# One fp32 product for the scores of the first 128 queries, in an attention and mixture-of-experts kernel

### Which function is being tuned?

```python
xn = _layernorm(x, axis=-1)
x = x + attention(xn) + ffn(xn)

# attention: 16 heads of size 64, keys and values from a latent of rank 128
latent_kv = x @ w_kv_down
k, v = split(latent_kv @ w_kv_up)
q = x @ w_q
att = einsum('bqhd,bkhd->bhqk', q, k) * 64 ** -0.5
att = where(causal, att, -inf); att = softmax(att, axis=-1)
y = einsum('bhqk,bkhd->bqhd', att, v) @ w_out

# ffn: 8 experts with the best 2 of each token, and a shared expert
out = sum over experts of where(chosen, mlp_e(x) * wmean_e, 0) + mlp_shared(x)
```

### What does the change do?

A buffer `qk0` holds fp32 copies of the query and the key of the first 128 tokens of a batch, for both heads; there is one buffer, not two in turn. ACT makes each of these copies (128 x 128, from PSUM) just ahead of the copy that it made before. It first waits until the first part of the scores of the period before is done (`p_S` at 6 i - 4), since these scores read the buffer. In the scores, tile 0 is made by one fp32 matmul for each head over 128 keys, after waits for the two copies; its three fp32r products over 256 keys are gone. Tiles 1 to 3 stay. `p_S` counts as before. Nothing else is changed.

```diff
+        qk0 = sb("qk0", [128, 2, 128])
...
                     for h in range(2):
                         w.wait_ge(*released(kind, i, 2 * j + h))
-                    for t, at, n in (((0, 0, 256), (1, 256, 256)), ((2, 0, 384),), ((3, 0, 512),))[j]:
+                    if j == 0:
+                        w.wait_ge(a_q0, i + 1)
+                        w.wait_ge(a_k0, i + 1)
+                        for h in range(2):
+                            r = slice(64 * h, 64 * h + 64)
+                            e.matmul(bank(kind, i, h)[:, 0:128], qk0[r, 1, :], qk0[r, 0, :], start=True, stop=True)
+                    for t, at, n in (((1, 256, 256),), ((2, 0, 384),), ((3, 0, 512),))[j]:
                         q = slice(128 * t, 128 * t + 128)
...
-                                if t and first is None:
+                                if first is None:
                                     done.then_inc(p_S, 1)
...
                     if i >= 2:
                         w.wait_ge(p_S, 6 * (i - 1))
+                    if i:
+                        w.wait_ge(p_S, 6 * i - 4)
+                    copy(qk0[:, 1, :], bank(kind, i, j)[:, 0:128]).then_inc(a_q0, 1)
                     copy(qk[:, i % 2, 0, 1, :], bank(kind, i, j)[:, :]).then_inc(a_q, 1)
                 elif kind == "key" and lag == 0:
                     w.wait_ge(p_k, i + 1)
                     if i >= 2:
                         w.wait_ge(p_S, 6 * (i - 1))
+                    if i:
+                        w.wait_ge(p_S, 6 * i - 4)
+                    e.activation(qk0[:, 0, :], bank(kind, i, j)[:, 0:128], ACT.Copy, scale=0.125).then_inc(a_k0, 1)
                     e.activation(qk[:, i % 2, 0, 0, :], bank(kind, i, j)[:, :], ACT.Copy, scale=0.125).then_inc(a_k, 1)
```

More of the change, by code:

```diff
@@ L335, in attention_moe_kernel @@
                                         "wo"))
-        a_wm, a_bt, a_tanh, a_hh, a_ys, a_iota = (
-            new_sem("a_" + n) for n in ("wm", "bt", "tanh", "hh", "ys", "iota"))
+        a_wm, a_bt, a_tanh, a_hh, a_ys, a_iota, a_q0, a_k0 = (
+            new_sem("a_" + n) for n in ("wm", "bt", "tanh", "hh", "ys", "iota", "q0", "k0"))
         v_cst, v_wlo, v_st, v_mv, v_xn, v_xtl, v_lg, v_ro, v_tot, v_sel, v_tk, v_lat, v_q, v_k = (
```

### What does the profiler show before the change?

One profiled execution on the slowest core, in us unless ns is written; L12 is line 12 of the kernel. 1 busy time (PEld: TensorE's weight loads), 2 busy tenths in 40 slices (PEclk: granted clock), 3 DMA queues, 4 the chain that ended last, 5 costly groups with the idle time before them and its releaser, 6 DMA issues.

```text
span 985.6 us, 20126 instructions
## 1 busy us (share of the span) xinstructions
PE 945.7 (96%) x7136; PEld 757.6 (77%) x7136; DVE 688.7 (70%) x2000; ACT 651.0 (66%) x1802; POOL 350.4 (36%) x349
## 2 busy tenths in 40 slices
PE   5679998999999999999999999999999999999998
PEld 4456776678788788887878888888878778777776
DVE  5779699585666666756576665756566686888884
ACT  3746666676766657667676766677666775677771
POOL 0231113454233253432534424344221445444441
PEclk9799999899999999999999999999999999999999
DMA  6497423463245354454343552537534442533321
GB/s 195 162 310 251 164 91 132 166 198 106 80 128 168 111 158 154 133 179 151 119 162 117 194 183 92 177 119 193 160 109 141 140 129 81 175 114 107 117 86 44
DMA packets 66002, 142.76 MB, mean 145 GB/s; under 512 B 7856, under 2 KB 40880, under 8 KB 64112
## 3 DMA queue, kind: packets, MB, share of 16 engines
q1 hardware_dynamic: 52896, 91.77, 28.4%
q0 software_dynamic: 12432, 49.29, 16.0%
q10 hardware_dynamic: 576, 0.42, 0.1%
HBM read 104.76 MB, written 36.70 MB: 144 GB/s over the span
## 4 chain that ended last, share of the span: by engine, by line
PE 83%; issue 7%; DVE 4%; DMA 3%; POOL 2%; ACT 1%; SPq 0%; POOLq 0%; DVEq 0%
PE PS L673 15%; PE PS L674 14%; PE PS L675 13%; PE PS L715 13%; PE PS L706 13%; PE PS L696 12%; DMA xr<-in_w_moe 2%; PE PS L823 2%; POOL hh L1363 1%; DVE acc L991 1%; DMA xs<-xs_scratch 1%; DVE pp L1250 1%; PE PS L721 1%; POOL rstd L1355 1%; DVE acc L1167 0%
## 5 line engine op out<-in xcount | busy, mean ns | idle before, releaser
L930 ACT ACTIVATE pp<-pp,nmax 128x128 f32<-128x128 f32 (+3 forms) x512 | 280.7, 551 | 93.9 <-DVE nmax L1250 93.9
L1250 DVE CUSTOM_DVE_ANT_0 pp<-PS,maskw 128x128 f32<-128x128 f32 (+3 forms) x512 | 215.2, 483 | 6.0 <-PE PS L696 4.7
L1411 POOL TENSOR_TENSOR yy<-yf,yy 128x512 fp32r<-128x512 f32 x63 | 81.5, 1294 | 278.4 <-ACT yy L864 277.9
L706 PE MATMUL PS<-ident,pp 128*128 128x128 f32 x1280 | 165.0, 275 | 0.1
L696 PE MATMUL PS<-qk 64*128 64x256 f32 (+2 forms) x1536 | 146.9, 337 | 14.6 <-issue 8.4
L706 PEld LDWEIGHTS PS<-ident,pp 128*128 128x128 f32 x1280 | 141.0, 140 | 14.9 <-issue 9.8
L715 PE MATMUL PS<-pt,vv 128*64 128x512 f32 (+3 forms) x1024 | 152.0, 439 | 0.0
L696 PEld LDWEIGHTS PS<-qk 64*128 64x128 f32 x1536 | 114.8, 191 | 30.1 <-issue 16.1
L715 PEld LDWEIGHTS PS<-pt,vv 128*64 128x64 f32 x1024 | 67.8, 136 | 90.4 <-issue 74.5
L864 ACT ACTIVATE pt<-PS 128x384 f32<-128x384 f32 (+1 forms) x215 | 108.6, 512 | 3.1 <-PE PS L706 3.1
L1256 DVE COPY pt<-PS 128x384 f32<-128x384 f32 x169 | 99.1, 591 | 12.8 <-PE PS L706 12.8
(11 more groups left out here) (168 smaller groups left out, 2039.3 us busy)
## 6 DMA issues: line engine op xcount, KB each, us to landing
rb<-rr_scratch SPq DMA_DIRECT2D x128, 128.0 KB
wr<-wm_scratch SPq DMA_DIRECT2D x16, 768.0 KB, 5.6
y_scratch<-acc SPq DMA_DIRECT2D x39, 256.0 KB
acc<-in_x SPq DMA_DIRECT2D x15, 512.0 KB, 5.5
wm_scratch<-hh SPq DMA_DIRECT2D x10, 768.0 KB, 4.0
xs_scratch<-wr SPq DMA_DIRECT2D x7, 1024.0 KB, 5.1
xs<-xs_scratch SPq DMA_DIRECT2D x7, 1024.0 KB, 4.8
xn_scratch<-acc SPq DMA_DIRECT2D x8, 512.0 KB, 3.1
```

What stands on the lines that cost most here:

```text
L706: done = e.transpose(o, pp[:, i % 4, P_AT[t] + 128 * kt:P_AT[t] + 128 * kt + 128], ident[:, :])
L930: e.activation(scores, scores, ACT.Exp, scale=-1.0, bias=nmax[:, b, t:t + 1], accum_out=rs[:, i % 4, 2 * t + h:2 * t + h + 1]).then_inc(a_ ...
L1250: e.tensor_tensor_reduce(pp[:, b, P_AT[t]:P_AT[t] + n], g[:, at:at + n], maskw[:, 512 - n:512], -1.0, 3e38, ALU.add, ALU.min, accum_out=nm ...
L1411: e.tensor_tensor(yy[:, i % 2, 1, :], yf[:, :], f32(yy[:, i % 2, 0, :]), ALU.subtract).then_inc(g_yl, 1)
```

### What were the times without the change?

| | us |
|---|---|
| median of 3 runs | 988.93 (988.71 to 989.89) |
| the profiled execution | 987.46 |
| its span | 985.6 |
| PE busy | 945.7 (96%) |
| DVE busy | 688.7 (70%) |
| ACT busy | 651.0 (66%) |
| POOL busy | 350.4 (36%) |

### What was expected?

PE was taken to bound the kernel from about 202 us. 42 of 52 blocks saving 0.124 us each made 5.2, less 0.3 and 0.1 for ACT: 4.8 us saved, 984.1 us forecast, range 981.0 to 988.6.

### What happened to the run time?

Change in run time: -0.68%.

| | us |
|---|---|
| changed kernel, median of 6 runs | 982.47 (981.12 to 984.76) |
| kernel before beside it, median of 6 | 989.21 (988.61 to 990.26) |
| ratio, 95% interval | 0.9932 (0.9921 to 0.9943) |
| the profiled execution of the changed kernel | 984.76, span 982.9 |

The changed kernel was timed twice more beside others: 0.9946 (0.9933 to 0.9958) and 0.9948 (0.9935 to 0.9962), where 0.9942 to 0.992 and 0.993 to 0.9946 had been expected. The mean of the three ratios is 0.9942: 5.7 us faster; the first value is the largest gain of the three. The forecast was 984.1 and 4.8 us; the direction, the range and the place of the gain were right.

The account below looks back on a forecast made before the run.

Parts of the forecast that it names:

- The bound and where it begins: PE sets the time from about 202 us; 52 of 64 score blocks, periods 12 to 63, lie behind that point.
- Removed on PE: In each score block, tile 0's six fp32r matmuls go: three steps of 0.117, 0.351 us.
- Added on PE: In each score block, two fp32 steps of 128 columns cost 0.227 us, leaving a gain of 0.124.
- Rival 3: Score blocks on PE: passes in strict order make three steps, 0.33 us, gain 0.02; 988.5 us; chance 0.09 with rival 5.
- ACT's copies: Two small PSUM copies a period on ACT, 0.25 us each (0.38 upper end), cost 0.3 late and 0.1 early.
- six such blocks: Odd blocks 49, 51, 57, 59, 61, 63, where the key's low half is tight: 0.05 us lost each, 0.3 together.
- The waits: ACT's new wait and PE's two are implied by existing ones: cost 0; a binding wait would cost a block 0.17.
- What is late next: The bank for the score block's third part holds back ten of 52 blocks, which gain nothing; 42 x 0.124 remains.
- the five that waited: Blocks, the first at 351.91 us, already waiting 0.17 us for a DVE copy freeing the third part's bank: no gain.
- the five with no slack: Blocks like that at 570.55 us, where PE would newly wait about 0.124 us for the third part's bank: no gain.
- The early part: Before 202 us PE doesn't bound: no gain; four blocks wait for the key's low half, 0.1 us lost.
- The sum: Whole kernel: 42 x 0.124 = 5.2 us saved, less 0.3 and 0.1 for ACT: 4.8 us, giving 984.1 us.

Follow-up runs that it names:

- fp32_twice: The changed kernel with each fp32 product of tile 0 made twice into the same place; ratio to the kernel before 1.0057.
- copies_only: The kernel before plus the two ACT copies and all new waits, scores still by three fp32r products; ratio to the kernel before 1.0019, 1.9 us slower.
- swap10: The changed kernel with the probability copies that free the third part's bank in ten blocks moved to the other engine; ratio to the kernel before 0.9927.
- tile1_too: The changed kernel with tile 1 also by one fp32 product per head, from small copies of 256 columns; ratio to the kernel before 0.9996.
- fp32r_128: The kernel before with tile 0's three fp32r products over 128 keys in place of 256; ratio to the kernel before 0.9994.
- copies_thrice: The changed kernel with two more small ACT copies ahead of each of its two, into a spare buffer; ratio to the kernel before 1.0014.

### Why was the prediction right, step by step?

- **The bound and where it begins.** Right. Between blocks 12 and 63 the changed kernel is 5.6 to 6.1 us shorter, with up to 0.6 of that at the load near 855 us, which isn't shown to be the change's doing; the mean of the ratios is 5.7. Block 12 was counted as the first that gains and doesn't.
- **Removed on PE.** Right: three steps of 0.117.
- **Added on PE.** I took 0.227 for two steps from a range of 0.22 to 0.234. The blocks went from 2.13 to 2.00 us, so a block gains 0.13 and the two steps cost 0.22. I had leaned towards the fp32r step of 0.117 as if both were bound by the same thing; the lower end, from attend's row, was the one that measured the same pass. Over some 41 blocks that is 0.3 to 0.4 us of the miss.
- **The rule on strict order.** Rival 3 took three steps from the rule of the Trainium skill (TensorE: Matmul & The Clock Gate, "The mechanism": matmuls start and end in program order), and there are two (ends at 0.38 and 0.49 after the start). The passes of a pair carry no head in the trace, so this alone doesn't show their order; fp32_twice does, where the second head's L697 stands ahead of the first head's L698. There the trace doesn't agree with the rule, taken by the kernel's order of issue.
- **ACT's copies.** A small copy lasts 0.27, within the bounds of 0.25 and 0.38, but delays the next only 0.17, as the timeline of the changed kernel shows:

```profile
880.50 0.28 ACT L927 ACTIVATE qk<-PS 128x128 f32<-128x128 f32 x1
880.67 0.59 ACT L928 ACTIVATE qk<-PS 128x512 fp32r<-128x512 f32 x1
...
881.30 0.69 DVE L1245 SCALAR_TENSOR_TENSOR qk<-PS,qk 128x512 fp32r<-128x512 f32 x1 [1.38 <-ACT qk L928]
...
882.20 0.38 PE L697 MATMUL PS<-qk 64*128 64x128 f32 x2
```

  The key's low half ends at 881.99, 0.21 ahead of the scores, where the earlier trace rows had 0.39. The 0.3 us that I had put down for six such blocks weren't lost. For the same reason, in the main, ACT's busy time grew by 16 us, not 32 (128 x 0.17 would still be 22). The Trainium skill has both in one place (ScalarE: Activation LUTs, "What ACT_TABLE_LOAD costs"): 186 ns and 0.833 ns an element with immediate scale and bias, and an overlap of 93 ns between neighbours. An estimate from that page for 128 elements is 0.29 for one copy and 0.20 from one to the next; the trace has 0.27 and 0.17.
- **The waits.** From block 12 on right: none binds. In copies_only, which has them all, the blocks are as long as before.
- **What is late next.** Right for all ten, and shown by swap10: the five that waited gave nothing, the five with no slack gave 0.01 to 0.02 each (2.12 in place of 2.13) and lost the rest in a new wait.
- **The early part.** I gave it 0.1 us of loss and no gain. Neither can be told from nothing by the change itself. That DVE runs there without pause was misread: from 118 to 202 us of the profile of before it is busy 70 of 84 us and waits 3.1 for ACT's high half of a query and 1.3 for that of a key, so the premise that it comes late by itself was not shown; that no loss shows there is luck as much as judgement.
- **The sum.** The 39 ordinary periods give 5.1, the one with the load and the last block 0.13 each, the ten 0.2 to 0.3: 5.6, and ACT nothing, beside a measured 5.7 with 0.7 to either side. The terms that were off are the step's length and the 0.4 for ACT; both were put too dear, so they don't cancel.

### What carries over to other kernels?

Count steps, not products. Here an fp32r step of 128 columns costs nearly what one of 256 does (0.11 and 0.117), while an fp32 pass costs 0.11 and 0.21: so at 128 columns two fp32 passes beat three fp32r steps, and at 256 they lose. Before counting a gain on the bound engine, look in each repeat for the wait that comes right behind it; here ten of 52 places gave it back, and moving copies that free those banks to the other engine recovered 2 us more. Where the whole time is noisy in one part, sum the periods of the quiet part: they agreed to 0.01 us over seven profiles. A price read from a row with the same operation at the same size is worth more than one read from a neighbour that merely is the closest in place.

### What did the runs show of the hardware?

- fp32 products of the two heads on the two row halves overlap fully though the kernel issues them head after head: 0.11 us for a step of 128 columns (fp32_twice, two steps 0.22), and two passes of 256 columns take 0.43 (tile1_too). In fp32_twice they also ran out of the kernel's order.
- An fp32r step of 128 columns also takes 0.11 (fp32r_128), of 256 columns 0.117. Why it isn't half isn't shown; weight loads and a slower rate would look alike here.
- Small copies of ACT from PSUM (128 x 128) are followed by the next copy after 0.17 us though each lasts 0.27 (the changed kernel and copies_thrice).
- The other order on ACT, the small copy behind the large one that DVE waits for, wasn't tried.
